# Decoder layer with mixture of experts: the last norm's scaling, the gates' division and a two-column copy move from VectorE to GpSimd

### Which function is being tuned?

```python
x = _layernorm(x + attn(x))                              # self attention, window covers all 112 tokens
# cross attention: scores = Q K / 4; top 32 of 375 per row; softmax; weighted sum of V; output projection
x = _layernorm(x + xattn(x, ctx))
logits = silu(x @ rw1 + rb1) @ rw2 + rb2                 # 8 experts
vals, idx = top_k(logits, 2)
w = softmax(logits where idx, -inf elsewhere)            # the gates
eh = silu(einsum('td,edh->teh', x, ew1) + eb1)
eo = einsum('teh,ehd->ted', eh, ew2) + eb2
x = _layernorm(x + (x + einsum('te,ted->td', w, eo)))    # the last layer norm
```

### What does the change do?

The last norm's scaling of xo goes from VectorE (step 4, round 2) to GpSimd, behind the reciprocal roots of step 4, whose order is turned round: first that of A, then that of D_. The gates' reciprocal and multiply become a power of minus one and a multiply on GpSimd, ahead of the gate's split. The copy of the two largest logits goes to GpSimd, and VectorE's match_replace on the logits moves one round later.

```diff
--- before.py
+++ after.py
@@ -155,7 +155,7 @@
         lg, lg_left = sb("lg", [T, 16]), sb("lg_left", [T, 16])
         lg_top, lg_take = sb("lg_top", [T, 8]), sb("lg_take", [T, 8])
         lg_nmax, lg_e = sb("lg_nmax", [T, 1]), sb("lg_e", [T, 2, NE])
-        gate_u, gate_sum, gate = sb("gate_u", [T, NE]), sb("gate_sum", [T, 2]), sb("gate", [T, NE])
+        gate_u, gate_sum, gate_inv, gate = sb("gate_u", [T, NE]), sb("gate_sum", [T, 1]), sb("gate_inv", [T, 1]), sb("gate", [T, NE])
         gate_left = sb("gate_left", [T, 2, NE])
         gateT = sb("gateT", [NE, T])
 
@@ -201,6 +201,7 @@
         rstd_ready = [sem(f"rstd_ready{n}") for n in range(3)]
         lg_top_ready, lg_nmax_ready = sem("lg_top_ready"), sem("lg_nmax_ready")
         lg_left_ready, lg_e_ready, gate_ready = sem("lg_left_ready"), sem("lg_e_ready"), sem("gate_ready")
+        gate_u_ready, gate_inv_ready, lg_take_ready = sem("gate_u_ready"), sem("gate_inv_ready"), sem("lg_take_ready")
         gate_split = sem("gate_split")
         silu_r1, silu_h, gated = sem("silu_r1"), sem("silu_h"), sem("gated")
         xo_ready = sem("xo_ready")
@@ -333,6 +334,10 @@
 
             def split_gate(D_):
 
+                pool.wait_ge(gate_u_ready, D_.at(1, 1))
+                nc.gpsimd.tensor_tensor(gate_inv[:, :], gate_sum[:, :], minus_one[0:T, 0:1], ALU.pow).then_inc(gate_inv_ready, 1)
+                pool.wait_ge(gate_inv_ready, D_.at(1, 1))
+                nc.gpsimd.tensor_tensor(gate[:, :], gate_u[:, :], gate_inv[:, :].to_broadcast([T, NE]), ALU.mult).then_inc(gate_ready, 1)
                 for part in range(PARTS):
                     pool.wait_ge(*((gate_ready, D_.at(1, 1)) if part == 0 else (gate_split, D_.at(2 * PARTS - 1, 2 * part))))
                     rest = gate[:, :] if part == 0 else gate_left[:, part - 1, :]
@@ -375,10 +380,13 @@
                         if C:
                             rstd(1, C)
                     if s == 4:
+                        if A:
+                            rstd(0, A)
                         if D_:
                             rstd(2, D_)
-                        if A:
-                            rstd(0, A)
+                            pool.wait_ge(rstd_ready[2], D_.at(1, 1))
+                            nc.gpsimd.tensor_scalar(xo[:, :], xo[:, :], ln_mv[2][:, 0:1], ln_rs[2][:, :], ALU.subtract, ALU.mult)\
+                                .then_inc(xo_ready, 1)
                     if s == 5 and A:
                         if is_first(A):
                             pool.wait_ge(bo_ready, 1)
@@ -386,6 +394,7 @@
                         nc.gpsimd.tensor_tensor(x1b[A.par][:, :], x1[:, :], bo_s[:, :], ALU.add).then_inc(x1b_ready, 1)
                     if s == 6 and C:
                         pool.wait_ge(lg_top_ready, C.at(1, 1))
+                        nc.gpsimd.tensor_copy(lg_take[:, 0:2], lg_top[:, 0:2]).then_inc(lg_take_ready, 1)
                         nc.gpsimd.tensor_tensor(lg_nmax[:, :], lg_top[:, 0:1], minus_one[0:T, 0:1], ALU.mult)\
                             .then_inc(lg_nmax_ready, 1)
 
@@ -696,16 +705,16 @@
                 nc.vector.tensor_tensor(lg[:, 0:NE], y_ps[0:T, 0:NE], rb2_s[:, :], ALU.add).then_inc(y_drained, 1)
                 hold(y_drained, C.at(len(Y_USES), Y_USES.index("logits") + 1))
                 nc.vector.max(lg_top[:, :], lg[:, 0:NE]).then_inc(lg_top_ready, 1)
-                dve.wait_ge(lg_top_ready, C.at(1, 1))
-                link(nc.vector.tensor_copy(lg_take[:, 0:2], lg_top[:, 0:2]))
+
+            def gate_others(C):
+
+                dve.wait_ge(lg_take_ready, C.at(1, 1))
                 nc.vector.match_replace(lg_left[:, :], lg_take[:, :], lg[:, :], LOWEST).then_inc(lg_left_ready, 1)
 
             def gate_softmax(C):
                 dve.wait_ge(lg_e_ready, C.at(1, 1))
-                link(nc.vector.scalar_tensor_tensor(gate_u[:, :], lg_e[:, 0, :], 1.0, lg_e[:, 1, :], ALU.mult, ALU.subtract,
-                                                    accum_out=gate_sum[:, 0:1]))
-                link(nc.vector.reciprocal(gate_sum[:, 1:2], gate_sum[:, 0:1]))
-                nc.vector.tensor_scalar(gate[:, :], gate_u[:, :], gate_sum[:, 1:2], None, ALU.mult).then_inc(gate_ready, 1)
+                nc.vector.scalar_tensor_tensor(gate_u[:, :], lg_e[:, 0, :], 1.0, lg_e[:, 1, :], ALU.mult, ALU.subtract,
+                                               accum_out=gate_sum[:, :]).then_inc(gate_u_ready, 1)
 
             def iteration(A, B, C, D_):
 
@@ -741,12 +750,12 @@
                         if at == (4, 3) and A:
                             dve.wait_ge(x0b_ready, A.at(1, 1))
                             residual_stats(0, "g1", A, "proj", x0, x1)
-                        if at == (4, 2) and D_:
-                            layernorm(2, D_, xo, xo_ready)
                         if at == (5, 0) and A:
                             layernorm(0, A, x1, x1_ready)
                         if at == (6, 2) and C:
                             gate_top2(C)
+                        if at == (6, 3) and C:
+                            gate_others(C)
 
             steps(dve, iteration)
```

### Where does the old version spend its time?

The page is one execution under the profiler, slowest core; times in us unless marked ns, Lnnn a source line. Parts: engine busy times, 40 slices in busy tenths (PEclk is TensorE's granted clock), DMA queues, the critical chain, the costliest instruction groups (busy, mean ns, idle before and its releaser), DMA issues.

```text
span 1179.5 us, 24973 instructions
## 1 busy us (share of the span) xinstructions
PE 1073.4 (91%) x8452; PEld 862.7 (73%) x8452; DVE 1026.2 (87%) x3156; ACT 798.8 (68%) x1982; POOL 460.9 (39%) x710
## 2 busy tenths in 40 slices
PE   2668789999999999999999999999999999989797
PEld 1445567877878787777877777778777777777685
DVE  0189999999999999999999999999989999999510
ACT  1234458687776869686877869686867869685642
POOL 3012233435263444435252534434352534434233
PEclk8666779999999999999999999999989999999899
DMA  3034101010100101010100001010101001000000
GB/s 113 3 110 204 29 1 31 1 32 3 30 5 8 28 5 31 6 30 1 30 5 25 10 7 29 5 30 1 33 3 30 6 7 28 5 5 6 1 5 4
DMA packets 23677, 27.94 MB, mean 24 GB/s; under 512 B 14488, under 2 KB 20352, under 8 KB 23296
## 3 DMA queue, kind: packets, MB, share of 16 engines
q1 hardware_dynamic: 22240, 16.63, 5.2%
q10 hardware_dynamic: 1312, 9.73, 2.0%
HBM read 20.83 MB, written 1.84 MB: 19 GB/s over the span
## 4 chain that ended last, share of the span: by engine, by line
PE 50%; DVE 20%; ACT 14%; issue 7%; SPq 4%; DMA 3%; POOL 1%; ACTq 0%; DVEq 0%; POOLq 0%
PE y_ps L833 16%; PE g L761 9%; DVE topn L647 8%; DVE left L655 7%; PE z_ps L761 7%; PE s_ps L761 5%; PE t_ps L819 5%; SPq L256 4%; ACT e_all L427 2%; ACT e_left L419 2%; PE g L803 2%; DMA qd_self<-qk_s 2%; ACT hid L454 2%; DVE top L641 2%; DVE left L651 1%
## 5 line engine op out<-in xcount | busy, mean ns | idle before, releaser
L655 DVE MATCH_REPLACE8 left<-topn,left 128x375 f32<-128x375 f32 x672 | 353.4, 533 | 0.0
L647 DVE MAX8 topn<-left 128x8 f32<-128x375 f32 x672 | 344.6, 540 | 3.8
L331 POOL TENSOR_TENSOR e_all<-e_all,e_left 128x375 f32<-128x375 f32 x224 | 216.5, 988 | 103.1 <-ACT e_left L419 102.9
L833 PE MATMUL y_ps<-ew_s,hid 128*112 128x256 f32 x1024 | 240.5, 385 | 0.0
L833 PEld LDWEIGHTS y_ps<-ew_s,hid 128*112 128x112 f32 x1024 | 177.2, 179 | 40.0 <-issue 3.4
L402 ACT ACTIVATE pT<-t_ps 125x384 f32<-125x384 f32 x224 | 112.9, 504 | 117.4 <-PE t_ps L819 115.6
L324 POOL TENSOR_TENSOR nmax<-top,minus_one 128x2 f32<-128x2 f32 x112 | 21.3, 191 | 375.1 <-DVE top L641 373.4
L819 PEld LDWEIGHTS t_ps<-ident,e_all 128*125 128x125 f32 x672 | 99.1, 195 | 73.5 <-issue 67.3
L350 POOL TENSOR_TENSOR hid<-hid,gate_bc 128x448 f32<-128x448 f32 x128 | 141.2, 1136 | 10.5 <-ACT gate_bc L402 10.5
L819 PE MATMUL t_ps<-ident,e_all 128*125 128x128 f32 x672 | 126.8, 299 | 18.6 <-ACT pT L402 17.5
L641 DVE MAX8 top<-s_ps 128x8 f32<-128x375 f32 x224 | 113.2, 545 | 26.0 <-PE s_ps L761 25.6
(11 more groups left out here) (127 smaller groups left out, 1449.5 us busy)
## 6 DMA issues: line engine op xcount, KB each, us to landing
ew_s<-in_ew ACTq DMA_DIRECT2D x2, 4096.0 KB
ctxT_s<-in_ctxT SPq DMA_DIRECT2D x16, 375.0 KB, 3.3
qd_self<-qk_s SPq DMA_DIRECT2D x128, 14.0 KB, 1.8
qd<-attT SPq DMA_DIRECT2D x128, 14.0 KB, 1.8
x<-in_x SPq DMA_DIRECT2D x16, 112.0 KB, 2.3
x0T<-in_xT SPq DMA_DIRECT2D x16, 112.0 KB, 2.1
out_x<-xo SPq DMA_DIRECT2D x16, 112.0 KB, 1.9
wqkv_s<-in_wqkv SPq DMA_DIRECT2D x1, 768.0 KB, 5.1
```

The source lines that it names most:

```text
L331: nc.gpsimd.tensor_tensor(e_all[p][:, j, :], e_all[p][:, j, :], e_left[:, j, :], ALU.subtract)\
L647: found[j] = step(nc.vector.max(topn[:, j, :], left[p][:, j, :]))
L655: ins = nc.vector.match_replace(left[p][:, j, :], topn[:, j, :], left[p][:, j, :], LOWEST)
L833: last = nc.tensor.matmul(y_ps[0:T, 0:D], hid[:, e, c, :], ew2_s[:, e, c, :], start=False, stop=(e == NE - 1 and c == HC - 1))
```

### How long did it take before?

| | before |
|---|---|
| time, median of 3 (lowest to highest) | 1181.63 us (1181.18 to 1187.26) |
| profiled execution: its time, its span | 1181.67 us, 1179.5 us |
| TensorE busy | 1073.4 us (91%) |
| VectorE busy | 1026.2 us (87%) |
| ScalarE busy | 798.8 us (68%) |
| GpSimd busy | 460.9 us (39%) |
| VectorE in the stretch 480 to 570 us | 87.82 of 90 us |
| TensorE in the stretch 480 to 570 us | 87.63 of 90 us |

### Faster or slower?

Change in run time: +2.6%.

| | before | after |
|---|---|---|
| time, median (lowest to highest), 4 runs each | 1181.41 us (1180.56 to 1187.26) | 1213.24 us (1209.06 to 1223.75) |
| ratio of after to before, 95% interval | | 1.0264 (1.0216 to 1.0312) |
| profiled execution: its time, its span | 1181.67 us, 1179.5 us | 1210.95 us, 1209.2 us |
| busy: TensorE, VectorE, ScalarE, GpSimd | 1073.4, 1026.2, 798.8, 460.9 us | 1079.9, 1020.8, 799.6, 492.9 us |

The kernel became slower by 2.6%, about 32 us. VectorE's busy time fell by only 5.4 us; its scalings of x, 32 in all, took 24.1 us in sum, against 13.2 us before.

A forecast was written before the change was run, and what follows sets the result against it. It took a loop through VectorE and TensorE as the bound. Delays of 0.9 to 1.1 us in some 13 iterations made 12 to 14 us, cut to 9 to 10 us: 1191 us, range 1173 to 1199.

The forecast's parts named there:

- A loop of two engines: Whole kernel: VectorE waits for TensorE's scores at step 4 (0.33 us), TensorE for ScalarE's kT copies in step 5 (0.5 us).
- VectorE's savings ahead of step 4 swallowed: VectorE before its step 4 wait: all that the change takes off, except xo, returns as longer waiting for scores.
- the rival that took VectorE for the true limit: Whole kernel: the 0.33 us wait is coincidence, about 1.3 us per sequence saved 16 times, about 1161 us; chance of faster 0.16.
- The chain through nmax, e_all and the copies of the keys to TensorE: Step 5: later nmax delays e_all, kT and TensorE's turn of x1 by 0.9 to 1.1 us in some 13 iterations.
- The root and the head start: GpSimd: D_'s root with small add and gaps, about 0.8 us; VectorE: xo's removal makes everything 0.3 us earlier.
- The size of xo on GpSimd: GpSimd, ahead of nmax of step 5: scaling xo takes between 0.5 and 0.72 us, the latter a same-size two-operand add.
- A little of it may be given back: ScalarE's slack and both ends of the run: they return part of 12 to 14 us, leaving 9 to 10 us.

### Why was the prediction wrong in size and right in direction?

The kernel became slower by 2.6%, from 1181.41 to 1213.24 us. The main cause: the scaling of the last norm (xo) and the root that it needs (D_'s), put into GpSimd's list at the end of step 4 behind A's root, hold up the negated maxima (nmax) of step 5. On them hangs a chain that ends at TensorE: ScalarE's e_all, its copies of the keys, TensorE's turn of x1. With this part alone the kernel took 1214.71 us, ratio 1.0243 to the kernel before (the whole change: 1.0264). With it undone and the rest kept the ratio was 0.9962. With the same work left on GpSimd but put behind the urgent operations of step 5 it was 0.9959. So it is the place in the list, not the amount of work. Ahead of nmax, xo also slowed VectorE's scaling of x1, from 0.41 to 1.27 us, which it no longer did when put later; but that isn't the loss, as the stretch behind the wait lasted 51.02 us with it wherever the clock stayed up, which is what it lasted in half of the iterations before (51.01 to 51.03 us).

- **A loop of two engines, with VectorE's savings ahead of step 4 swallowed.** This held. With only the gates' division and the copy moved, about 1 us per sequence was off VectorE and the time fell by 0.4%; VectorE's wait for scores grew from 25.6 to 36.9 us. So the rival that took VectorE for the true limit, at about 1161 us, failed: with all of the moved work off VectorE and nothing held up, the ratio was 0.9959.
- **The chain through nmax, e_all and the copies of the keys to TensorE.** This held in every link. e_all started 3.24 us behind x1's statistics (507.20 less 503.96), against 1.55 us before (502.43 less 500.88).
- **The root and the head start: right.** D_'s root with its small add was put at 0.8 us and took 0.78 us. What comes off VectorE between the two waits was put at 0.3 us: counted from TensorE's last turn of another x before it, x1's statistics came 0.32 us earlier (10.24 us behind that turn, against 10.56 us). The 1.69 us by which e_all starts later behind the statistics, less this 0.32 us, are the 1.36 us by which TensorE's wait grew, within 0.01 us.
- **The size of xo on GpSimd: wrong.** It was put between 0.5 and 0.72 us, the upper end from a GpSimd add of the same tile. It measured 1.23 us in all 16 places, also at the end of the run where VectorE stood idle. TensorE's wait grew by 1.36 us an iteration, not by 0.9 to 1.1 us. That is 18 us in 13 iterations, where 12 to 14 us were summed.
- **"A little of it may be given back": the step that failed most.** Of 12 to 14 us for the longer wait the forecast kept 9 to 10 us, for slack that it expected in ScalarE and at the ends of the run. Nothing was given back, and the loss about doubled. Behind the longer wait TensorE's granted clock fell from 1.00 to 0.50, its 1.2 GHz level, in 11 of 13 iterations. Iterations without a fall lasted 66.6 us, those with one 68.1 to 69.1 us, against 65.23 us in half of the iterations of the kernel before, where the clock behind this wait was 1.00 in all 13. Behind the turn of x1 the iterations differ by the fall alone: 51.02 us without it, 52.5 to 53.5 us with it. Over 12 iterations this was 18.0 us beside 16.3 us for the wait itself. The sum had priced the wait alone, as if TensorE went on at the same speed behind it.

The Trainium skill, in "TensorE: Matmul & The Clock Gate", section "What's actually happening", says that the clock is throttled by how busy TensorE has been recently and has two levels, 1.2 and 2.4 GHz. The rows agree on the two levels: 0.50 and 1.00, with a fall behind a wait of 1.84 us in which TensorE was busy 0.06 of 1.90 us.

Left open: why two of the 13 iterations kept the clock at the same wait. With the scaling of xo and the turned roots moved alone the clock fell behind all 13 waits of 1.79 to 1.86 us; with only half of xo's columns scaled it fell behind one wait of 1.75 us and behind none of the 12 of 1.34 to 1.42 us. No run held the clock up at the same wait, so its share of the loss is read from the iterations and not from an experiment. Nor does a run part D_'s root (0.78 us) from xo (1.23 us).

### What carries over to other kernels?

Before moving an operation to an engine that has idle time, read what stands behind it in that engine's list: GpSimd was busy 39% of the time, and yet about 2 us in front of one small operation cost 2.6%, while the same work about 2.9 us later cost nothing. Price a moved operation by its own form on the new engine, and a longer wait of TensorE by the clock behind it as well as by its length. When one of two coupled engines is relieved, look for the next place at which it waits for the other: what is saved ahead of that place is mostly lost.

### What did the runs show of the hardware that was not expected?

- A subtract and multiply with two per-row scalars on a 112x256 f32 tile took 1.23 us on GpSimd, more than its two-tensor add of the same tile (0.73 us); with 128 columns it took 0.81 us. From these two, an estimate is 0.42 us for 128 columns and 0.4 us fixed.
- VectorE's own subtract and multiply of that form (0.41 us alone) took 1.27 us when it began beside the one on GpSimd, and ended 0.14 us behind it. In the run with half of the columns it took 2.88 us and ended 0.15 us behind the last of four GpSimd operations. In the kernel before it kept its 0.41 us beside a subtraction of exponentials on GpSimd that had some 0.25 us to go, and again ended 0.15 us behind it. Why it came through behind one operation in one run and behind four in another isn't shown; GpSimd left no gap between them in either. VectorE's max8 and match_replace kept their 0.54 and 0.53 us beside GpSimd's work. The Trainium skill, in "GPSIMD Engine Reference", section "Key points", says that GpSimd shares its SBUF interfaces with VectorE and that VectorE's instructions in a two-port mode, or with two inputs from SBUF, contend with it. The traces agree that this form is held up beside GpSimd: in the run with half of the columns for 2.47 us of its 2.88 us.
